# The last quarter of the first node pass, moved from one edge loop to another

## The diff under test

The first node pass keeps its order and its work, but its groups 42 to 55 leave loop e and go into loop g. They get other buffers there: products in `pY` alone (they took `pX`), rows in scratch 7 and 11, and for the odd groups the masked rows in `PT` instead of scratch 4 and 5. The wait for the Gram matrix moves from ahead of loop f to the end of loop g.

```diff
@@ sync engine
             def loop_e(q, i, u, more):
                 if more:
                     ea_load(q + 1, 1 - u)
-                    p1_load(q + (3 * EG + 3), 1 - u)
-                p1_store(q + 3 * EG, u)
...
@@ in its loop_g
+                if not isinstance(q, int):
+                    p1_load(q + (3 * EG + 2), u)
                 wait(sp, d2["zc"], d2["zc"].done(q))
                 sp.dma_start(zdT_dram[bass.ds(q, 1), :, :].rearrange("a p c -> p (a c)"), flat(d2_zT(u))).then_inc(d2_st[u], 16)
-
+                p1_store(q + 3 * EG, u, masked_g)
...
@@ PE, loop_e
                 last.then_inc(s2["xT"].sem, 1)
-                if more:
-                    p1_mm(q + (3 * EG + 2), i + (3 * (EG // 2) + 1), u)
...
                 columns(pZ, ((w1a, flat(YS[:, span(q), :])), (w1b, WK[:, 10 + u, :]))).then_inc(s2["z1"].sem, 1)
-                if more:
-                    p1_gram(q + (3 * EG + 1), 1 - u)
...
@@ PE, loop_g
                 add_rows(pX, lambda k: scratch(3 + u)[:, k, :]).then_inc(d2["zd"].sem, 1)
+                if not first:
+                    p1_gram(q + (3 * EG - 1), 1 - u, masked_g)
                 wait(pe, s4["zc"], s4["zc"].prev(q))
                 hold(pe)
                 columns(pZ, ((w2a, flat(YS[:, span(q), :])),), stop=False)
                 wait(pe, s4["sc"], s4["sc"].done(q))
                 add_rows(pZ, lambda k: GS[:, u, k, 0:D]).then_inc(s4["zs"].sem, 1)
+                if more:
+                    p1_mm(q + (3 * EG + 1), i + (3 * EG // 2 + u), 1 - u, pY)
...
+            p1_mm(3 * EG, 3 * EG // 2, 0, pY)
+            each_lagged(pe, loop_g)
+            p1_gram(NG - 1, 1, masked_g)
...
@@ ACT, loop_e
                 A(YS[:, span(q), :], pYt, ACT.Copy).then_inc(s2["xTc"].sem, 1)
-                if more:
-                    p1_second(q + (3 * EG + 1), i + (3 * EG // 2 + u), 1 - u)
...
                     s2_first(q + 1)
-                    p1_first(q + (3 * EG + 2), u)
...
@@ ACT, loop_g
             def loop_g(q, i, u, more):
+                p1_first(q + 3 * EG, u, pY, rows_g)
                 wait(act, d2_st[u], i * 16)
                 wait(act, d2["zd"], d2["zd"].done(q))
                 hold(act)
                 A(d2_zT(u), pXt, ACT.Copy, accum_out=col(S1, q)).then_inc(d2["zc"].sem, 1)
                 A(scratch(6), pXt, ACT.Square, accum_out=col(S2, q)).then_inc(d2["sq"].sem, 1)
+                p1_second(q + 3 * EG, u, rows_g)
                 wait(act, s4["zs"], s4["zs"].done(q))
                 hold(act)
                 A(Z[:, span(q), :], pZt, ACT.Copy).then_inc(s4["zc"].sem, 1)
...
@@ DVE, loop e
                     stats(s2["bn"], s2["ag"], q, lambda k: GS[:, u, k, 0:D], 0)
-                    p1_this(3, q, i, u)
                     invert(s2["r"], q, R3, SD3, s2["sqrt"])
...
                     dve.sem_inc(s2["s"].sem, 1)
-                    p1_next(3, q, u)
...
@@ DVE, loop g
                     last.then_inc(d2["sc"].sem, 1)
+                    p1_first(q + 3 * EG, u, pY, rows_g)
                     wait(dve, gathered[u], i * (16 * G) + (5 * 8 * G * EG + 16 * G))
                     hold(dve)
                     for k in range(G):
                         last = ts(GS[:, u, k, 0:D], GS[:, u, k, 0:D], col(RC, q, k), None, ALU.mult)
                     last.then_inc(s4["sc"].sem, 1)
+                    p1_second(q + 3 * EG, i + 3 * (EG // 2), u, rows_g, masked_g)
```

More of the change, by code:

```diff
@@ L196, in masked, with masked_g, rows_p1, rows_g @@
             return (XM[:, :, :], WK[:, 4:6, :].rearrange("p a c -> p (a c)")[:, 0:G * CW].rearrange("p (k c) -> p k c", k=G))[u]
+        def masked_g(u):
+            return (XM[:, :, :], PT[:, 0, :, :])[u]
+        def rows_p1(u):
+            return scratch(2 + u)
+        def rows_g(u):
+            return scratch((7, 11)[u])
         def elu_exp(u):
@@ L382, in p1_load, with p1_store @@
                 sp.dma_start(WK[:, u, :], xT[bass.ds(q, 1), :, :].rearrange("a p c -> p (a c)")).then_inc(p1_x[u], 16)
-            def p1_store(q, u):
+            def p1_store(q, u, of=masked):
                 wait(sp, p1["xm"], p1["xm"].done(q))
-                sp.dma_start(x2_dram[bass.ds(q, 1), :, :].rearrange("a p (k f) -> p (a k) f", k=G), masked(u)[:, :, 0:D]).then_inc(p1_st[u], 16)
+                sp.dma_start(x2_dram[bass.ds(q, 1), :, :].rearrange("a p (k f) -> p (a k) f", k=G), of(u)[:, :, 0:D]).then_inc(p1_st[u], 16)
             def table_view(n, q, width):
@@ L451, in _ @@
             boundary(0, CW)
-            with sp.Fori(0, EG // 2) as i:
+            with sp.Fori(0, EG // 2 - 2) as i:
                 for u in (0, 1):
@@ L457, in _ @@
                     agg_store(1, q, i, u, D)
+            for q in range(EG - 4, EG):
+                if q + 2 * EG + 3 < 3 * EG:
+                    p1_load(q + 2 * EG + 3, 1 - q % 2)
+                p1_store(q + 2 * EG, q % 2)
+                agg_store(1, q, q // 2, q % 2, D)
             boundary(1, D)
@@ L472, in _ @@
             sp.wait_ge(bd_sc, 32)
-            wait(sp, p1["gram"], p1["gram"].prev(NG))
+            wait(sp, p1["gram"], p1["gram"].prev(3 * EG))
             for u in (0, 1):
-                sp.wait_ge(p1_x[u], 16 * (NG // 2 + 1))
+                sp.wait_ge(p1_st[u], 16 * (3 * EG // 2))
             def d1_load(q):
@@ L515, in loop_g @@
                     d2_sums(q + 1, 1 - u)
+                if not isinstance(q, int):
+                    p1_load(q + (3 * EG + 2), u)
                 wait(sp, d2["zc"], d2["zc"].done(q))
                 sp.dma_start(zdT_dram[bass.ds(q, 1), :, :].rearrange("a p c -> p (a c)"), flat(d2_zT(u))).then_inc(d2_st[u], 16)
+                p1_store(q + 3 * EG, u, masked_g)
+            wait(sp, d1["s"], d1["s"].prev(EG))
+            p1_load(3 * EG, 0)
+            p1_load(3 * EG + 1, 1)
             d2_load(0, 0)
@@ L765, in p1_mm, with p1_gram @@
                 last.then_inc(p1["mm"].sem, 1)
-            def p1_gram(q, u):
+            def p1_gram(q, u, of=masked):
                 wait(pe, p1["xm"], p1["xm"].done(q))
                 for k in range(G):
-                    last = mm(acc[:, 0, 0:D + 1], masked(u)[:, k, 0:D], masked(u)[:, k, 0:D + 1], start=False, stop=False, skip_group_check=True)
+                    last = mm(acc[:, 0, 0:D + 1], of(u)[:, k, 0:D], of(u)[:, k, 0:D + 1], start=False, stop=False, skip_group_check=True)
                 last.then_inc(p1["gram"].sem, 1)
@@ L836, in body @@
                     agg_sums(n, q)
-                    if n == 1 and more:
+                    if n == 1 and not isinstance(q, int):
                         next_rows(q, i, u)
@@ L873, in loop_e @@
                 columns(pZ, ((w1a, flat(YS[:, span(q), :])), (w1b, WK[:, 10 + u, :]))).then_inc(s2["z1"].sem, 1)
-                if more:
-                    p1_gram(q + (3 * EG + 1), 1 - u)
-            p1_mm(3 * EG + 1, 3 * (EG // 2), 1)
-            p1_gram(3 * EG, 0)
             each_group(pe, loop_e)
-            wait(pe, p1["s"], p1["s"].prev(NG + 1))
+            wait(pe, p1["s"], p1["s"].prev(3 * EG))
             def d1_transpose(q, i, u):
@@ L932, in add_rows, with loop_g @@
                 return last
-            def loop_g(q, i, u, more):
+            def loop_g(q, i, u, first, more):
                 wait(pe, d2["sq"], d2["sq"].prev(q))
@@ L945, in loop_g @@
                 add_rows(pZ, lambda k: GS[:, u, k, 0:D]).then_inc(s4["zs"].sem, 1)
-            each_group(pe, loop_g)
+                if more:
+                    p1_mm(q + (3 * EG + 1), i + (3 * EG // 2 + u), 1 - u, pY)
+            wait(pe, d1["T2c"], d1["T2c"].done(EG - 1))
+            p1_mm(3 * EG, 3 * EG // 2, 0, pY)
+            each_lagged(pe, loop_g)
+            p1_gram(NG - 1, 1, masked_g)
             gr.passed(pe)
@@ L1055, in square_sums, with p1_first @@
                 last.then_inc(st.sem, 1)
-            def p1_first(q, u, of=pX):
+            def p1_first(q, u, of=pX, rows=rows_p1):
                 wait(act, p1["xm"], p1["xm"].prev2(q))
@@ L1062, in p1_first @@
                 hold(act)
-                square_sums(tiles(of), scratch(2 + u), SS1, p1["sq"])
+                square_sums(tiles(of), rows(u), SS1, p1["sq"])
                 wait(act, p1["sq"], p1["sq"].done(q))
@@ L1067, in p1_first, with p1_second @@
                 A(SD1, SS1, ACT.Sqrt, bias=eps_ln[:, 0:1], scale=1.0 / D).then_inc(p1["sqrt"].sem, 1)
-            def p1_second(q, h, u):
+            def p1_second(q, u, rows=rows_p1):
                 wait(act, p1["sqrt2"], p1["sqrt2"].prev(q))
@@ L1072, in p1_second @@
                 hold(act)
-                square_sums(scratch(2 + u), scratch(JUNK), SS2, p1["sq2"])
+                square_sums(rows(u), scratch(JUNK), SS2, p1["sq2"])
                 wait(act, p1["sq2"], p1["sq2"].done(q))
@@ L1125, in _ @@
                     p1_first(q + 1, 1 - u, (pY, pX)[u])
-                    p1_second(q, i, u)
+                    p1_second(q, u)
             ns_in.passed(act)
@@ L1136, in loop_c @@
```

(32 more changed lines are left out.)

## The program it belongs to

```python
def reference(x, src, dst, edge_attr, edge_weight, ...):
    x = layernorm(x + L0(x))      # (segment_sum((x*ns @ W)[src], dst)*nd + b | x) @ W_aggr + b_aggr
    x = layernorm(x + L1(x))      # relu(segment_sum((x*ns)[src], dst)*nd @ W + b)
    x = layernorm(x + L2(x))      # below
    x = layernorm(x + L3(x))      # segment_sum(weight*x[src], dst) @ W.T + b

def L2(x):
    h = concat([x[row], edge_attr], 1)
    h = elu(batchnorm(h @ W1 + b1))                       # statistics over the edges
    agg = segment_sum(h, col) / max(cnt, 1)
    return elu(batchnorm(concat([x, agg], 1) @ W2 + b2))  # statistics over all nodes
```

## The kernel as it stood

| what | value |
| --- | --- |
| median of 3 runs | 1840.64 us (1838.62 to 1846.3) |
| profiled execution, its own time | 1839.66 us |
| its span in the profile | 1837.9 us |
| PE busy | 1270.7 us, 69% |
| DVE busy | 1165.9 us, 63% |
| ACT busy | 1069.3 us, 58% |
| POOL busy | 842.4 us, 46% |
| loop e | from about 665 to 875 us of the span |
| loop g | from about 1072 to 1212 us of the span |

### Its profile

How to read it: one execution, slowest core, us unless ns; L and a number is a source line. 1 busy time by engine, 2 the same in 40 slices (tenths; PEclk the granted TensorE clock), 3 DMA queues, 4 the chain that set the end, 5 groups by cost and what they waited for, 6 DMA issues and landing times. The chain is left out here.

```text
span 1837.9 us, 33209 instructions
## 1 busy us (share of the span) xinstructions
PE 1270.7 (69%) x7732; PEld 1013.4 (55%) x7732; DVE 1165.9 (63%) x4363; ACT 1069.3 (58%) x4475; POOL 842.4 (46%) x857
## 2 busy tenths in 40 slices
PE   3774754886567647776666657769898999996420
PEld 1442544776456535454555535558786877885320
DVE  6665565774678667775798832236476777776750
ACT  0332544785588635544677622338676777778960
POOL 4674676000666164444655246731132333332775
PEclk9988677998799867777798878879999999998565
DMA  4111454555355534443555555622388454553321
GB/s 113 48 49 60 128 144 141 148 156 147 94 156 162 164 90 126 133 130 88 144 163 170 162 160 178 186 90 70 118 276 270 140 156 149 155 160 112 100 73 38
DMA packets 267244, 245.60 MB, mean 134 GB/s; under 512 B 21178, under 2 KB 229959, under 8 KB 267195
## 3 DMA queue, kind: packets, MB, share of 16 engines
q1 hardware_dynamic: 245114, 207.24, 37.1%
q0 software_dynamic: 22080, 37.82, 7.9%
HBM read 145.88 MB, written 100.37 MB: 134 GB/s over the span
## 5 line engine op out<-in xcount | busy, mean ns | idle before, releaser
L600 POOL DMA_INDIRECT GS<-sums,IX x294 | 290.5, 988 | 117.5 <-issue 85.5
L600 POOL DMA_INDIRECT GS<-in_x,IX x196 | 200.3, 1022 | 75.9 <-issue 52.8
L668 POOL TENSOR_TENSOR GS<-WK,pn 128x896 f32<-128x896 f32 x56 | 113.7, 2030 | 235.8 <-ACT pn L1382 235.8
L1054 ACT ACTIVATE WK<-WK 128x128 f32<-128x128 f32 x490 | 143.9, 295 | 36.8 <-issue 19.2
L693 POOL DMA_INDIRECT out<-YS,OUTI x98 | 103.8, 1059 | 50.4 <-issue 28.6
L1054 ACT ACTIVATE WK<-pX 128x128 f32<-128x128 f32 x350 | 91.3, 291 | 59.6 <-DVE XM L1609 36.1
L764 PEld LDWEIGHTS pX<-wM,WK 128*128 128x128 f32 x700 | 108.9, 244 | 25.5 <-issue 25.5
L764 PE MATMUL pX<-wM,WK 128*128 128x128 f32 x700 | 120.3, 339 | 0.0
L770 PE MATMUL acc<-XM 128*128 128x129 f32 x392 | 63.0, 324 | 76.0 <-DVE XM L1609 75.5
L600 POOL DMA_INDIRECT GS<-lookup_dram,IX x98 | 94.5, 964 | 38.6 <-issue 27.2
L630 POOL DMA_INDIRECT sums<-LR,REPI x4 | 4.0, 1012 | 219.5 <-issue 138.5
(11 more groups left out here) (367 smaller groups left out, 4046.9 us busy)
## 6 DMA issues: line engine op xcount, KB each, us to landing
WK<-x_dram SPq DMA_DIRECT2D x60, 448.0 KB, 3.9
WK<-in_xT SPq DMA_DIRECT2D x58, 448.0 KB, 4.6
out<-GS SPq DMA_DIRECT2D x56, 448.0 KB, 3.2
sums<-PT SPq DMA_DIRECT2D x42, 448.0 KB, 3.0
x_dram<-XM SPq DMA_DIRECT2D x32, 448.0 KB, 4.7
x_dram<-WK SPq DMA_DIRECT2D x28, 448.0 KB
WK<-sums SPq DMA_DIRECT2D x28, 448.0 KB, 5.2
sums<-PT SPq DMA_DIRECT2D x14, 462.0 KB, 4.0
```

Of the source, the lines that this page charges most:

```text
L600: pool.indirect_dma_start(GS[:, u, k, 0:width], None, rows_of, bass.IndirectOffsetOnAxis(ap=IX[:, u, k:k + 1], axis=0)).then_inc(gathered[ ...
L668: pool.tensor_tensor(GS[:, u, :, 0:D], scratch(10 + u), pn[:, u, 4, :].unsqueeze(2).broadcast_to([P, G, D]), ALU.mult)\
L1054: last = A(junk[:, k, 0:D], src_t[:, k, :], ACT.Square, accum_out=ss[:, k:k + 1])
```

## Forecast, written ahead of the run

Loop e was taken as bound by a once-a-group chain through ACT, DVE and PE, loop g by POOL's gathers, then by PE after the change. Loop e's -43 us and loop g's +29 us gave -14 us, near 1828 us (1812 to 1846).

## Timing with the edit

Slower: a run takes 1.1% more time than it did.

The change made the kernel slower: 1858.16 us (1856.72 to 1862.0, 4 runs) against a median of 1839.8 us for the kernel before. The ratio on record is 1.0107 with a 95% interval of 1.0084 to 1.0129; these two medians alone give 1.0100. Forecast was 1828 us. The profiled execution after has a span of 1856.7 us, 18.8 more than before.

The account below looks back on a forecast made before the run.

Parts of the forecast that it names:

- the chain of one round: Loop e: root, layer norm, transposes, copy, columns, two ACT passes, next root bound it, at 14.6 us a round.
- the node products: Loop e: they sit between the copy and the columns; taking them out shortens the round by about 3.7 us.
- the term for the clock: Loop e: PE, less busy, may sag below its granted clock of 0.77; 0.6 us a group added, giving 11.5 us.
- the forecast sum: Whole kernel: loop e -43 us and loop g's stretch +29 us make -14 us, a little faster.
- the 10.9 us: Loop e: the round of 14.6 us shortened by about 3.7 us, before 0.6 us was added for the clock.
- PE would take over from POOL's gathers: Loop g: PE, not POOL's gathers at 9.7 us a group, sets the pace, at 11.8 us a group.
- PE's own work: Loop g: PE's old work and the node work, scaled to a clock of 1.0, sum to 10.7 us a group.
- the 1.1 us of hand-overs: Loop g: allowance of 1.1 us a group for handovers, taking PE's 10.7 us to 11.8 us.
- the chains through ACT and DVE: Loop g: these chains are shorter than PE's 11.8 us a group, so they do not set the pace.
- the start: Loop g: its first node group runs while POOL fills the first buffer, giving about 3 us back.
- the last Gram product with its wait: End of loop g: a last Gram product and its wait add some 3 us.
- The rival that the forecast named: Loop g: node chain makes PE wait, 14 us a group (+60), loop e gives 35; 1866 us; 0.10 for slower.

## Review

### Why the prediction was wrong

**The main cause: PE's clock in loop e fell and took most of the gain.** The prediction read the chain of one round rightly: root, norm, transposes, copy, columns, two passes over them. It also read rightly that the node products sat in it for about 4 us. What failed is the term for the clock: 0.6 us a group was allowed for a clock that "may sag" below 0.77. The node work had been keeping PE's clock up. Without it PE waits 4.7 us in the round read, the granted clock over the loop was 0.62, which is 1.2 GHz for about three quarters of the time, and transposes and columns took 1.76 + 5.7 us against 1.31 and 3.65 in the round read before the change. So a group took 13.7 us where 11.5 had been forecast and 14.7 was the measure before. Fourteen rounds saved 14 us where 43 were forecast; this is 29 of the 33 us by which the forecast sum (-14) missed the measured span (+18.8). That it is the clock is shown and not only argued: with two idle products a group in PE's gap, which nobody reads, the round fell to 11.4 us at transposes of 0.98 and columns of 3.3 us, and the kernel, with more work, from 1.0107 to 0.9922 of the time before (1828.4 us). With three it was 10.7 us a round and 1818.3 us. A round bound by the hand-overs would not have moved. At a clock of 0.98 the round is thus near the 10.9 us that the forecast had before its term for the clock; that term was 0.6 us and should have been about 3 (13.7 - 10.7). (The forecast's sum of -14 us from 1840.6 is 1826.6 us and not 1828, which changes nothing here.)

The Trainium skill has this rule: its page "TensorE: Matmul & The Clock Gate", section "Part 1: The HAM clock gate", says that "the default state is throttled, and activity releases the throttle", between 1.2 and 2.4 GHz. The traces agree in both directions: 0.77 to 0.62 in the loop that lost work, 0.86 to 0.96 in the loop that gained it.

**Loop g: the number came out, in part by luck.** The forecast was that PE would take over from POOL's gathers (9.7 us a group) as what sets the pace. It put PE's own work at 10.7 us a group and allowed 1.1 us more for hand-overs, 11.8 us in all. Measured were 11.5 us a group at a clock of 0.96. But the 1.1 us of hand-overs were not there, and 1.2 us stood in their place that the forecast did not have. The node work brought `Sqrt` into a loop that was entered with another table set, and ACT loaded a table 12 times, 1.28 us each, twice in every second group. DVE's rows and through them PE waited for that. With the right set loaded once ahead of the loop a group took 10.3 us, with PE busy 98% of the time, and the kernel was at 1.0004 of the time before (1842.0 us). The forecast said that the chains through ACT and DVE were short enough to cost nothing; with the loads they were not. The sum for the stage came out by errors that cancel: 29 us net were forecast, and 21.2 + 3.0 + 4.7 = 28.9 measured. The loop's rounds cost 21.2 us where 29 were forecast, the start lost 3.0 us where it was to give 3 back, and the last Gram product with its wait took 4.7 us more where 3 were forecast.

The kernel before loaded no table in loop g, and none inside the loops that the same squares and roots ran in. Its trace did hold a sign, though. An early loop on ACT that only copies (28 to 160 us) loaded a table seven times, once in each turn of its body:

```profile
L1111 ACT ACT_TABLE_LOAD x7 | 9.0, 1283 | 28.4 <-DMA GS<-in_x,IX 28.3
```

So a load can stand inside a loop and come again with every turn. The rest had to be read from the code: which function follows which at the loop's entry. Loop f, just ahead, uses `Ln` and `Exp`, and a set for these is loaded ahead of it; the node work uses `Square` and `Sqrt`.

The Trainium skill's page "ScalarE activation tables: per-element evaluation and per-set limits", section "Table sets in the compiler and the runtime", says that "The back end places the table loads per block". The trace agrees: the loads stand inside the body of loop g and came again six times, from 1075.55 to 1197.7 us. The page "ScalarE: Activation LUTs", section "What ACT_TABLE_LOAD costs", gives 2.66 us for a switch with its drain; here ACT's next instruction started 1.29 us after the start of the load (1101.71 to 1103.00), so the measured 1.28 is the one to use.

**The rival that the forecast named** was a loop g at 14 us a group with a low clock, and 35 us saved in loop e, ending at 1866 us. The time came near that, for another reason: loop g's clock was high, and it was loop e that saved too little.

**What the change is worth without the two side effects.** With two idle products a group in loop e and the table set loaded once ahead of loop g, the kernel took 1802.6 us, 0.9791 of before. Moving the work off loop e's chain pays here once PE is kept busy there and the table set is settled first. The kernel before was not run with idle products in its own loop e, where the clock was 0.77, so how much of this gain could be had without the move is not shown.

### What to carry to other kernels

When work leaves a loop whose chain goes through PE, cost the rest of the chain at the lower clock: what PE has left to do may run at 1.2 GHz, as three quarters of loop e did here. Filler products in a gap that PE waits out anyway gave that back here; two and three products a group, the counts that were tried, both fit the gap. When a function of ACT moves into another loop, ask which table set is active at the loop's entry, and load the right one once ahead of it.

### What the runs showed that was not expected

- Idle work pays, and more of it paid more: two products a group (3.17 us in a gap of about 5) gave a clock of 0.92 in the stretch from 690 to 830 us, three gave 0.98; without them it was 0.63. Rounds were 11.4, 10.7 and 13.7 us. With three the filling took 4.67 us of the gap and left PE 0.3 us of idle time or none ahead of the transposes; more than three were not tried.
- Two table loads of 1.28 us in every two groups cost 2.4 us of these two groups' time (23.0 to 20.5), nearly their whole length, though ACT was busy only 118 of 163 us in the loop.
- Loop e's first root came at 664.8 us after the change, 665.2 with the table set loaded once, 670.0 with two idle products, 661.4 with three and 663.4 with both edits. The code ahead of it is the same but for one wait of PE, and the two kernels with two idle products do not differ there at all: some microseconds between single traces are no effect of an edit, and the comparison is safer loop by loop.
